# Gated layer: the second group's bias of the second product as a VectorE addition to its x1 rows

## The edit

For the second group of a pair (`g[1] % 2 == 1`) the bias product is left out on TensorE, and each of the four `W2` products starts its own quarter of the bank. VectorE instead adds a row of b2, less beta, to the group's x1 rows, into the `y` buffer of that group, after the selections are built and ahead of the gamma products; `first_sum` then adds bank 6 to that buffer in place. The first group keeps the bias product. One row more is loaded with `rows`, and beta is taken off it once.

```diff
--- before.py
+++ after.py
@@ -251,8 +251,8 @@
         brow_all = sb("brow_all", [PARTS, len(rows2), D], BF16)
         brow_bf = {n: brow_all[:, k:k + 1, :].to_broadcast([PARTS, J, D]) for k, n in enumerate(rows2)}
         ones_bf = sb("ones_bf", [PARTS, P], BF16)
-        rows_all = sb("rows_all", [P, 3, D])
-        gamma, beta, b2a = (rows_all[:, k:k + 1, :] for k in range(3))
+        rows_all = sb("rows_all", [P, 4, D])
+        gamma, beta, b2a, b2_row = (rows_all[:, k:k + 1, :] for k in range(4))
 
 
         xin = [sb(f"xin{u}", [P, J, D]) for u in range(BODY)]
@@ -319,7 +319,7 @@
         B = {**layer_sems("b", GIN + " y stats chain normed", outs=BODY), "loads": 2,
              "x": h1, "w1": weights["W1b"], "b1": bias["b1b"], "w2": weights["W2b"], "b2": brow_bf["b2b"], "norm": True, "any": False, "no": 1, "banks": SLOTS, "sels": 2}
         C = {"name": "c", "outs": SLOTS, **sems("c", "index built edgeT edges logits gatemm half msgT msgmm msg xT xTs sumT aggT w1 hid w2 y "
-                                      "stats chain normed wb y2 stats2 out"),
+                                      "stats chain normed wb biased y2 stats2 out"),
              "in": slot_sems("c_in", UNITS), "res": slot_sems("c_res", UNITS), "gathered": slot_sems("c_gathered", UNITS), "att": slot_sems("c_att", UNITS),
              "msgs": slot_sems("c_msgs", UNITS), "blocks": slot_sems("c_blocks"), "stored": slot_sems("c_stored"), "x": x1, "any": False, "no": 2, "sels": SLOTS}
 
@@ -449,7 +449,7 @@
 
             return t + (L["no"] * (ROW + 1) + 1)
 
-        BIAS_STEPS = 7
+        BIAS_STEPS = 8
         TABLE_STEPS = BLOCKS + 2 * BLOCKS + 2
 
         def run_layers(eng, layers):
@@ -558,6 +558,7 @@
                 bias_step(v.tensor_tensor(b1_x[:], bias["b1"], beta_terms[:, 2:3], ALU.subtract))
                 bias_step(v.tensor_single_scalar(half_gate_bias[:], half_gate_bias[:], 0.5, ALU.mult))
                 bias_step(v.tensor_single_scalar(half_bm[:], half_bm[:], 0.5, ALU.mult))
+                bias_step(v.tensor_tensor(b2_row, b2_row, beta, ALU.subtract))
                 assert done[0] == BIAS_STEPS
 
             def tables(A):
@@ -772,8 +773,12 @@
 
                 def first_sum(g, stats):
                     s = g[1] % SLOTS
+                    rows = xin[g[1]][:]
+                    if g[1] % 2 == 1:
+                        dve.wait_ge(C["biased"], unit_upto(g[0], g[1] // 2))
+                        rows = y[:, s]
                     dve.wait_ge(C["w2"], upto(*g))
-                    v.tensor_tensor(y[:, s], by_j(banks[6]), xin[g[1]][:], ALU.add).then_inc(C["y"], 1)
+                    v.tensor_tensor(y[:, s], by_j(banks[6]), rows, ALU.add).then_inc(C["y"], 1)
                     dve.wait_ge(C["y"], upto(*g))
                     row_stats(y[:, s], stats, C["stats"])
 
@@ -799,6 +804,14 @@
                         scales.go()
                 if last and not pair:
                     scales.end()
+                if pair:
+
+                    g = member(pair, 1)
+                    dve.wait_ge(C["in"][pair[1]], 16 * 2 * (pair[0] + 1))
+                    if scaled:
+                        dve.wait_ge(C["normed"], upto(*member(scaled, 1)))
+                    v.tensor_tensor(y[:, g[1] % SLOTS], xin[g[1]][:], b2_row.to_broadcast([P, J, D]), ALU.add).then_inc(C["biased"], 1)
+                    scales.go()
                 if scaled:
                     for i in range(2):
                         g = member(scaled, i)
@@ -980,9 +993,10 @@
                     if not isinstance(g[0], int) or number(*g) > 0:
 
                         pe.wait_ge(C["y"], number(*g))
-                    te.matmul(acc, ones_bf[:], brow_bf["b2"], start=True, stop=False)
+                    if i == 0:
+                        te.matmul(acc, ones_bf[:], brow_bf["b2"], start=True, stop=False)
                     for j in range(J):
-                        ins = te.matmul(acc[:, j, :], hid[i][:, j, :], weights["W2"][:], start=False, stop=(j == J - 1))
+                        ins = te.matmul(acc[:, j, :], hid[i][:, j, :], weights["W2"][:], start=(i == 1), stop=(i == 1 or j == J - 1))
                     ins.then_inc(C["w2"], 1)
 
                 if tile:
@@ -1437,7 +1451,7 @@
     given["weights"] = _np.ascontiguousarray(_np.concatenate(matrices, 1))
     given["columns"] = _np.ascontiguousarray(_np.stack([given[n] for n in (
         "L0_gnn_b1a", "L0_gnn_b1b", "L1_gnn_bs", "L1_gnn_bd", "L1_gnn_ba", "L1_gnn_bm", "L1_gnn_b1", "L1_gnn_beta")], 1))
-    given["rows"] = _np.concatenate([given["L1_gnn_gamma"], given["L1_gnn_beta"], given["L0_gnn_b2a"]])
+    given["rows"] = _np.concatenate([given["L1_gnn_gamma"], given["L1_gnn_beta"], given["L0_gnn_b2a"], given["L1_gnn_b2"]])
     given["bias_rows"] = bias_rows([given["L0_gnn_b2b"], given["L1_gnn_b2"], given["L1_gnn_beta"]])
     given["pairs"] = pair_constants()
     given["node_tiles"] = node_tiles(given["x"])
```

## The computation

```python
def _L1_gnn_ref(e, a, src, dst, Ws, bs, Wd, bd, Wa, ba, Wm, bm, W1, b1, W2, b2, gamma, beta):
    gate_logits = e[src] @ Ws + bs + (e[dst] @ Wd + bd) + (a @ Wa + ba)
    msg = jax.nn.sigmoid(gate_logits) * (e[src] @ Wm + bm)
    agg = jax.ops.segment_sum(msg, dst, num_segments=e.shape[0])
    h = jax.nn.silu(jnp.concatenate([e, agg], axis=-1) @ W1 + b1)
    upd = h @ W2 + b2
    x = e + upd
    mu = jnp.mean(x, axis=-1, keepdims=True)
    var = jnp.mean((x - mu) ** 2, axis=-1, keepdims=True)
    return (x - mu) * jax.lax.rsqrt(var + LN_EPS) * gamma + beta
...
x = _layernorm(x + _L1_gnn_ref(x, edge_index, ...), axis=-1)
```

## Where the time went without the edit

| what | value |
|---|---|
| median of 3 runs | 1374.34 us (1374.01 to 1377.32) |
| profiled execution | 1377.02 us, its span 1375.2 us |
| busy over the span | TensorE 1245.9 us (91%), VectorE 1068.1 (78%), ScalarE 963.3 (70%), GpSimd 919.5 (67%) |
| busy in the 100 us from 1100 to 1200 us, in stage C | TensorE 100.00, VectorE 88.10, ScalarE 96.18, GpSimd 68.14 |
| granted TensorE clock in that stretch | 1.00 of full speed |

### One profiled run, no edit

How to read it: one execution, slowest core, us unless ns; L and a number is a source line. 1 busy time by engine, 2 the same in 40 slices (tenths; PEclk the granted TensorE clock), 3 DMA queues, 4 the chain that set the end, 5 groups by cost and what they waited for, 6 DMA issues and landing times.

```text
span 1375.2 us, 31833 instructions
## 1 busy us (share of the span) xinstructions
PE 1245.9 (91%) x7663; PEld 993.1 (72%) x7663; DVE 1068.1 (78%) x3953; ACT 963.3 (70%) x2060; POOL 919.5 (67%) x942
## 2 busy tenths in 40 slices
PE   1899999999969999999995699999999999999992
PEld 1778778777758777777774477777777777777771
DVE  4566656656539999999998168888888888888887
ACT  0344444444417777777777368999999999999988
POOL 3777777777567777777776777776666666666200
PEclk9999999999989999999998899999999999999996
DMA  3889989889668888888894466676666666677642
GB/s 88 273 279 283 291 260 294 279 270 287 211 210 253 275 278 270 267 270 265 266 279 163 145 195 203 203 225 209 209 212 207 213 206 216 207 215 210 183 132 96
DMA packets 196948, 312.73 MB, mean 227 GB/s; under 512 B 33662, under 2 KB 68972, under 8 KB 196898
## 3 DMA queue, kind: packets, MB, share of 16 engines
q1 hardware_dynamic: 166642, 250.15, 54.0%
q0 software_dynamic: 30112, 61.84, 18.5%
q10 hardware_dynamic: 144, 0.20, 0.1%
HBM read 209.61 MB, written 102.45 MB: 227 GB/s over the span
## 4 chain that ended last, share of the span: by engine, by line
PE 59%; DMA 11%; DVE 10%; issue 10%; POOL 5%; ACT 3%; DVEq 1%; POOLq 0%; ACTq 0%; SPq 0%
PE bank L912 7%; PE bank L974 6%; PE bank L985 6%; PE bank L960 6%; DMA xsrc<-in_x,index 5%; PE bank L921 5%; POOL xsrc L1187 5%; DMA xsrc<-h,index 5%; PE bank L932 4%; PE bank L1000 3%; PE bank L1022 3%; PE bank L1010 3%; PE bank L1012 3%; PE bank L1013 3%; PE bank L954 3%
## 5 line engine op out<-in xcount | busy, mean ns | idle before, releaser
L1187 POOL DMA_INDIRECT xsrc<-h,index x270 | 267.3, 990 | 96.0 <-issue 67.4
L1059 ACT ACTIVATE outt<-ysum,off,rstd 128x128 f32<-128x128 f32 x784 | 322.8, 489 | 6.1 <-DVE off L653 6.1
L1074 ACT ACTIVATE hid<-bank,columns 128x512 f32<-128x512 f32 x196 | 134.7, 687 | 271.2 <-PE bank L921 268.9
L1187 POOL DMA_INDIRECT xsrc<-in_x,index x270 | 257.0, 952 | 89.2 <-issue 69.5
L611 DVE TENSOR_SCALAR sel<-consts,dst_local 128x188 f32<-128x188 f32 (+6 forms) x1026 | 292.9, 314 | 0.2 <-issue 0.2
L912 PE MATMUL bank<-sel,xsrc 128*128 128x188 f32 (+6 forms) x1368 | 229.1, 307 | 50.7 <-DMA xsrc<-h,index 26.1
L932 PEld LDWEIGHTS bank<-weights_all,hid 128*128 128x128 f32 x1568 | 206.7, 192 | 81.9 <-issue 79.1
L1187 POOL DMA_INDIRECT esrc<-x,tile_index x196 | 188.4, 961 | 99.4 <-issue 54.6
L912 PEld LDWEIGHTS bank<-sel,xsrc 128*128 128x128 f32 x1368 | 206.5, 193 | 60.3 <-issue 45.5
L1187 POOL DMA_INDIRECT edst<-x,tile_index x196 | 200.8, 1024 | 65.1 <-issue 59.2
L618 DVE BATCH_NORM_STATS2 stats<-ysum 128x6 f32<-128x256 f32 x588 | 222.1, 419 | 3.4
(11 more groups left out here) (125 smaller groups left out, 1985.8 us busy)
## 6 DMA issues: line engine op xcount, KB each, us to landing
xin<-in_node_tiles SPq DMA_DIRECT2D x98, 256.0 KB, 4.7
xin<-h SPq DMA_DIRECT2D x98, 256.0 KB
xres<-in_x SPq DMA_DIRECT2D x98, 256.0 KB
xin<-x SPq DMA_DIRECT2D x98, 256.0 KB, 3.3
h<-outt SPq DMA_DIRECT2D x97, 256.0 KB
x<-outt SPq DMA_DIRECT2D x97, 256.0 KB
out_dram<-outt SPq DMA_DIRECT2D x97, 256.0 KB
xsrc<-msgs SPq DMA_DIRECT2D x270, 64.0 KB
```

Source lines behind the costliest of these rows:

```text
L1059: last = a.activation(outt[u % L["outs"]][:, j, :], value[:, j, :], ACT.Identity, bias=ln["off"][:, c:c + 1], scale=ln["rstd"][:, c:c + 1])
L1074: a.activation(hid[s][:], by_j(banks[2 + s]), ACT.Relu, bias=L["b1"][:, 0:1]).then_inc(L["hid"], 1)
L1187: g.indirect_dma_start(dest, None, rows, bass.IndirectOffsetOnAxis(ap=index, axis=0)).then_inc(done, 16)
```

## Expected

TensorE was taken to bound the gated layer, with a three-engine loop already as long; 0.6 less 0.1 less 0.22 us, with up to 0.1 slack, gave net 0.2 to 0.3 us in some 48 steps: 1385 us, range 1370 to 1393.

## Timing with the edit

Change in run time: +0.99%.

The kernel with the change takes 1388.17 us (median of 4 runs, 1386.87 to 1392.19) against 1374.41 us for the kernel before beside it. The ratio is 1.0099, with an interval of 1.0085 to 1.0113: 1.0% slower, some 13.8 us. The profiled execution took 1388.75 us, its span 1386.1 us (1375.2 before).

The account below looks back on a forecast made before the run.

Parts of the forecast that it names:

- The mechanism that it named: Gated layer: the VectorE addition ahead of `off` lengthens a loop through VectorE, ScalarE and TensorE already as long as TensorE's step.
- VectorE's idle time lies behind the loop and can't pay: Gated layer: VectorE's some 1.4 us idle per step lies before the next second-group sum, not where the addition stands.
- The loop gets longer by 0.6 us, less 0.1 because one more link of the chain hides between long operations: VectorE ahead of `off`: the added 128x512 addition lengthens the loop by about 0.6 us, less 0.1, per step.
- The loop gets shorter by the product's 0.22 us: TensorE, second group: leaving out the bias product shortens the loop by 0.22 us per step.
- Up to 0.1 us of slack: Loop through `off` and `hid`: up to 0.1 us of slack per step against TensorE's step.
- A net 0.2 to 0.3 us in each of some 48 steps: Gated layer: the loop's net lengthening per step, 10 to 14 us over some 48 steps.
- The other side: `off` has more slack, ScalarE absorbs the delay, the product's 0.22 us return in full: 1364 us; faster by over 0.3%: 0.16.

## Afterwards

### Why the prediction was right, with one term too large and one too small

The prediction was 1385 us, slower; measured were 1388.17 us against 1374.41, 1.0% slower, inside its range of 1370 to 1393 us. The mechanism that it named is the one the runs show; that the net size came out as well is in part luck, as two of its terms were off in opposite directions.

**The main cause.** The addition stands on VectorE ahead of the last links of the variance chain, and a loop through three engines waits for that chain: VectorE's sum of the second group, its statistics and the chain up to `off`, ScalarE's normalisation and Silu (`hid`), TensorE's second product, and that sum again. With the addition moved behind `off`, the same work took 1372.93 us in place of 1388.17, and at the end of the step 1371.16. With the product kept and the addition alone made in the first place, the kernel took 1389.82 us against 1375.23 before. So the loss comes from the place of the addition, neither from the amount of VectorE work nor from the rebuilt product. The loop can be seen to bind: in the changed kernel the second product's weights follow `hid` by 0.05 us in 31 of 34 steps; before, they followed it by 0.05 to 0.31 us, 0.11 on the mean.

Mean times of a step, read off the timelines of some 35 steps between 870 and 1290 us (us; from one sum of the second group to the next; the parts are rounded on their own):

| kernel | step | sum to end of `off` | `off` to start of `hid` | `hid` | end of `hid` to next sum |
|---|---|---|---|---|---|
| before | 11.64 | 7.09 | 2.36 | 0.67 | 1.51 |
| changed | 11.89 | 7.60 | 2.36 | 0.67 | 1.26 |
| addition alone, product kept | 11.93 | 7.52 | 2.36 | 0.67 | 1.39 |
| product out, no addition | 11.51 | 7.03 | 2.40 | 0.67 | 1.41 |
| addition behind `off` | 11.57 | 7.02 | 2.38 | 0.67 | 1.51 |
| addition at the end | 11.55 | 7.04 | 2.43 | 0.68 | 1.40 |

Point by point:

- *VectorE's idle time lies behind the loop and can't pay.* Right. Before, VectorE waited 1.14 us ahead of the second group's sum on the mean, more than the addition's 0.68 us; after, it still waited 0.89. The 0.25 us between are only what the way from `hid` to that sum lost (1.51 to 1.26).
- *The loop gets longer by 0.6 us, less 0.1 because one more link of the chain hides between long operations.* Right in the changed kernel: `off` ends 0.51 us later in the step (7.60 against 7.09). With the product kept it was 0.43 us (7.52). The Trainium skill, "VectorE: DVE Perf Modes", section "The TRN2 errata", gives (N+151)/0.96 ns for an addition of two operands in 32 bits, an estimate of 691 ns for 512 elements; the additions ahead of `off` in the changed kernel took 682 and 692 ns on the mean, so this trace agrees to about 1%.
- *The loop gets shorter by the product's 0.22 us.* This term was sized too large. The measured part after the end of `hid` is 1.26 us against 1.39 us with the product kept: 0.13 us. Without the bias product ahead of it the first weight load of the second product is no longer hidden, and that product's row grows from 1.06 to 1.15 us. That cause is read from the rows; no run was made for it alone.
- *Up to 0.1 us of slack.* A little too small. Before, 1.51 us passed from the end of `hid` to the next sum, and 1.39 where the loop binds with the product kept, so 0.12 us of it was slack. The prediction read this off one step; ScalarE waited for `off` in 17 of 34 steps before and in all 34 after, so the loop was nearly as long as TensorE's step and not quite.
- *A net 0.2 to 0.3 us in each of some 48 steps.* Right, because the errors of the last two terms work against each other: 0.51 less 0.13 less 0.12 is 0.26, the step's 11.89 less 11.64 is 0.25, and 48 such steps make 12 us. The stage became 12.4 us longer in the profiled executions; the ratio's interval stands for 11.7 to 15.5 us.
- *The other side: the loop has slack, and 1364 us come out.* It did not happen, and not even leaving out the addition gives that time: with the product out and nothing in its place the kernel took 1369.32 us, 5.9 us less than before and not 10.8. TensorE was busy 100.00 of 100 us before, and still the loop had only 0.12 us of slack. The Trainium skill, "Perfetto Trace Analysis", section "Identifying the Most-Contended Engine", says that the busy share of matmuls is not a good measure of how close TensorE is to roofline, and asks for MFU and the busy share of weight loads instead. In this trace the two shares differ, with 77.47 us of weight loads beside the 100.00 of matmuls; no run here shows what the lower share would be worth.

Three things stay open. VectorE's part of the loop is 0.08 us shorter with the product kept than in the changed kernel, which is why their steps differ by 0.04 us and not by 0.13. The difference is there when the addition starts (3.92 us after the sum in place of 4.01), so it arises among the statistics and selections ahead of it; why is not known. With the product out and nothing added, TensorE's waits for ScalarE's message rows grew from 1.7 to 5.3 us between 900 and 1300 us, which is about the part of the gain that is missing; what delays those rows was not tested. With the addition behind `off` the gain is 2.3 us rather than 5.9, and there the first group's sum, now behind the addition, holds the second product: its weights start 0.29 to 0.33 us after `hid` in every step. With the addition at the end of the step the gain is 4.1 us, not told apart from either, and no run was spent on it.

### What to carry to other kernels

In this kernel an engine's idle time was worth something only at its place: before an operation is moved to an engine with time to spare, follow what the next engine waits for, and put the operation behind the last result that a loop through several engines needs. Then look which path it delays in the new place, as there was one here too, over the first group's sum. Here 0.68 us of VectorE work in a step cost some 19 us ahead of `off` (1388.17 against 1369.32 us for the kernel with neither product nor addition), 3.6 us behind it and 1.8 us at the end of the step. When TensorE shows as fully busy, look at how little time lies between the links of the other paths: before the change, gaps of 0.03 us between `off` and the normalisation and 0.12 us between `hid` and the second product's weights, in one step of the timeline, were the sign that a second loop was nearly as long. Taking a product of 0.22 us out of TensorE's step then brought 5.9 us and not 10.8, a little over half.

### What was not expected of the hardware

- A bias product of 0.22 us in the chain gave back 0.13 us where TensorE waits for its operand, as the next product's first weight load was no longer covered (1.15 us in place of 1.06 us for the four quarters).
- With the product out and nothing added, the step was 11.51 us, longer than either limit alone: TensorE's would be 11.42 us (11.64 less 0.22) and the loop's 11.39 (11.64 less its 0.12 of slack and the 0.13 of the product), both estimates from the table. The second product's weights followed `hid` by 0.05 to 0.33 us there, from step to step, and TensorE waited 19 times in some 34 steps for the message rows. That such changing waits take the rest of the gain fits these numbers and is not shown by a run.
